# Image 1's crossed halves, the split scaling and the order of bias additions, changed in a state-space kernel

## The chip, the cores and the metric

The kernel runs on one core of a Trainium2 chip. The metric is the device time of one execution in microseconds. Engines: PE (TensorE), DVE (VectorE), ACT (ScalarE), POOL (GpSimd, which also issues the indirect DMAs) and SP (SyncE, which issues the plain DMAs). Each runs its own list of instructions in order; semaphores order them among each other.

## The reference

Input x: 16 images, 256 channels, 32 x 32 places (1024 tokens), float32. Two residual steps follow one another. The first scales each channel by a small gate computed from the mean over the image (a softmax over 8 experts). The second is a selective scan:

```
xz = silu(in_proj_w @ groupnorm(x) + b);  x_ssm, res, gate = split(xz, 3)
xf = silu(conv1d_3taps(x_ssm))                      # depthwise, along the tokens
dt, B, C = split(dbc_w @ xf + dbc_b)                # for each of 2 heads; 8 states
permute the tokens of each head by a score (perm)
h_t = exp(dt A) h_(t-1) + dt B_t x_t;  y_t = C_t h_t + D x_t
undo the permutation
out = x + silu(out_proj_w @ (y * silu(gate) + res) + b)
```

## The kernel before

The 16 images are worked on in 8 phases of two (NB = 2, images 0 and 1 of a phase; 256 channels are CT = 2 tiles of 128). The scan runs by chunks of L = 16 tokens: within a chunk by matrices of weights, across chunks by states. A head's 1024 tokens are 128 places of 8 tokens, one tile of tokens g for each of 8 (NT = 8).

The phases are a pipeline written out by hand: in `cycle(i)` every engine does the scan of phase i, and parts of phases i+1 and i+2. Nothing plans it; each engine's order is the order of the text. For the change these matter:

- **SP, `cycle` (L397).** Loads x of phase i+2 into the buffer that phase i-1 has left (L402), so behind the store of phase i-1's output; stores y of both heads (`store_y`, L384); when phase i+1 is scattered, reads its rows back in token order (`store_c`, `load_rows`, `load_c`); stores the output. `store_y` sends rs to yt_scratch, where one row holds one token of both images. It uses three DMAs for a head: image 0 whole, image 1 in two halves of 64 partitions, each sent to the places of the other half.
- **POOL, `cycle` (L483).** Scales image 0 of phase i+2 (`scale_x`, L432, two instructions, waits for the loaded x and for the phase's parameters); scatters phase i+1's token rows to xt_scratch in scan order (`scatter`, L448, 16 indirect DMAs; the first waits for two of the phase's three bias additions, then for four older things, the ninth for the third addition, L453); scales image 1; waits until the scatters have landed; gathers phase i's y back to image order (`gather`, L469, 8 indirect DMAs a head, waiting for `y_stored`).
- **DVE, `cycle` (L1228).** For head 0 of phase i (from phase 1 on): first half of the scan over the states (`scan`, L1100), the token weights (`token_weights`, L1174), the bias of phase i+1's image 0 and of half of image 1's tiles (`add_bias`, L1042), second half of the scan, the rest of image 1's bias, the block of weights for PE (`weights_block`, L1196), then `carried` (L1116), which waits for PE's `carry` and adds what the other chunks carry in, and `factors` and `token_products` (L1169, two instructions) of head 1. In phase 0 the scan and the block come ahead of the three additions.
- **PE, `cycle` (L1566).** The rows of phase i+1's image 1, two units of `gate`, `carry`, two more units, `within` (L1499, inside the chunks, two halves of four tiles) and `from_states` (L1515) for head 0, the same for head 1, then `project(i + 2, 0)` (L1433, which waits until POOL has scaled image 0 of that phase; 8 matmuls, recorded as 16) and `project(i + 2, 1)` (image 1), `residual`, `turn_back` (L1540, waits for all gathers of a head), `output`.

`within` multiplies 64 x 64 blocks. Image 0's blocks read partitions 0-63 and write 0-63 of a PSUM bank, or 64-127 and 64-127. Image 1's are crossed: they read 0-63 and write 64-127 and the other way round, in a bank of its own. The four are issued one after another for each tile g, after the waits for both banks. The constant table `own` puts what the states add for image 1 in the same crossed places. A float32 matmul is recorded as two.

Of the kernel before, what the change touches and what calls it, by code (L numbers as in the profile page):

```python
# [23 lines left out]
P = 128  # L24
B, C, IMG = 16, 256, 32
N = IMG * IMG
CT = C // P
H, S = 2, 8
E, R = 8, 16
NB = 2  # L30
PH = B // NB
NT = N // P
# [45 lines left out]
def constants():  # L78
# [12 lines left out]
        diag=(r % L) == c[:, :L],  # L91
        block=(r // L) == to_within, behind=(r // L) > to_within, earlier=(r // L) < c[:, :CPT], again=(0 * r + c[:, :H * Q]) % NT > 0, own=(within ^ (image * (CPT // 2))) == c[:, :CPT],
        carry=(image == to_image) & (state == to_state) & (within < to_within),
# [5 lines left out]
def build(nc, x_d, w1g_d, b1g_d, w2_d, b2_d, inw_d, inb_d, dww_d, dwb_d, dbcw_d, dbcb_d, alog_d,  # L99
          alogt_d, dpar_d, mob_d, outw_d, outb_d, const_d, out_d):  # L100
    with ExitStack() as ctx:
# [215 lines left out]
        def _(sp):  # L317
# [66 lines left out]
            def store_y(i, h):  # L384

                sp.wait_ge(r_drained, i * R_U + (h + 1) * 4)

                for b, p0, parts, to in ((0, 0, P, 0), (1, 0, P // 2, P // 2), (1, P // 2, P // 2, 0)):
                    sp.dma_start(bass.AP(yt_d, (h * N + to * NT) * NB * P + b * P, [[NT * NB * P, parts], [NB * P, NT], [1, P]]),
                                 v(rs, h * NT * NB * P + b * P, (NB * P, NT), (1, P), parts=parts, p0=p0)).then_inc(y_stored[h], 16)  # L390

# [31 lines left out]
        def _(pool):  # L423
# [45 lines left out]
            def gather(i, h):  # L469
                hold(y_stored[h], 48 * (i + 1))  # L470
                if h == 0:
# [11 lines left out]
            def cycle(i):  # L483
                if i < PH - 2:
                    scale_x(i + 2, (0,))
                if i < PH - 1:
                    scatter(i + 1)
                if i < PH - 2:
                    scale_x(i + 2, (1,))
                if i < PH - 1:  # L490
                    scattered(i + 1)
                for h in range(H):
                    gather(i, h)
# [44 lines left out]
        def _(act):  # L538
# [174 lines left out]
            def residual(i, par, units=range(E_U)):  # L713
                if not last_phase(i):

                    for h in range(H):
                        act.wait_ge(y_stored[h], 48 * (i + 1))
                elif units[0] == 0:

                    act.wait_ge(rows_scattered, 256 * PH)  # L720
# [90 lines left out]
        def _(dve):  # L811
# [416 lines left out]
            def cycle(i):  # L1228
# [11 lines left out]
                else:  # L1240
                    scan(i, 0, 0)
                    token_weights(i, 0)
                if more:
                    add_bias(i + 1, 0, 0, NT)
                    add_bias(i + 1, 1, 0, BIAS_TILES)
                if not first(i):
                    scan(i, 0, 1)
                if more:
                    add_bias(i + 1, 1, BIAS_TILES, BIAS_TILES)
                if not first(i):  # L1250
                    weights_block(i, 0)
                carried(i, 0)
                factors(i, 1)
# [90 lines left out]
        def _(pe):  # L1344
# [154 lines left out]
            def within(i, h, half, before):  # L1499

                for b in range(NB):
                    pj_slot(2 * half + b, None, None, before)
                if half == 0:
                    pe.wait_ge(mblk_ready, i * H + h + 1)
                for g in range(half * 4, half * 4 + 4):
                    for b in range(NB):


                        for p0 in (0, P // 2):
                            own = dict(parts=P // 2, p0=p0)  # L1510
                            to = dict(parts=P // 2, p0=P // 2 - p0 if b else p0)
                            nc.tensor.matmul(v(pj[2 * half + b], g % 4 * P, (1, P), **to), v(mblk, (b * NT + g) * P // 2, (1, P // 2), **own),
                                             x_rows(h, b, g, **own), start=(g % 4 == 0), stop=False, skip_group_check=True)
# [203 lines left out]
```

## Time and profile before

| | |
|---|---|
| median of 3 runs | 842.26 us (841.2 to 842.28) |
| the profiled execution | 842.28 us, its span 840.5 us |
| mean granted PE clock | 0.939 of full speed |
| busy, share of the span | PE 88%, DVE 71%, ACT 61%, POOL 42% |
| one phase, 1 to 5 | 88.0 us |

The span is the time from the first to the last instruction; the execution's own time is 1.8 us longer. Times in the views are microseconds from the start of the span. A row of a time line may merge instructions of one kind (xN), its duration is from the first's start to the last's end, and the bracket is the idle time of the engine before it and what ended it. In the chain of waits each piece is followed back to what released it. "issue" means that no wait is seen. The table by stage gives for a stretch (from:to) its length, then busy time with the count of records for PE, PE's weight loads, DVE, ACT and POOL, then the granted PE clock as a share of full speed, the busy share of the DMA engines and the GB/s that they moved. Phase i's own part begins on PE with its first chunk sums: phase 1 at 235.3, phase 3 at 411.2, phase 6 at 675.3, phase 7 at 754.0.

### The profile page before, as it was taken

The numbers are of one execution on the slowest core, as the hardware profiler recorded it, in microseconds if no ns is written. First come the engines' busy times: TensorE is split into PE (matmuls) and PEld (weight loads), VectorE is DVE, ScalarE is ACT, GpSimd is POOL, SyncE is SP. The second block draws the span as 40 slices with busy tenths as digits, with TensorE's granted clock in tenths as the row PEclk, the third lists the DMA queues.
The fourth block names the chain that finished last, engine by engine and source line by source line (L and its number), as shares of the span: only waits on it lengthen the run. The fifth ranks groups of instructions, "written<-read, shape, count | busy, mean of one in ns | idle before, by whom it ended". The sixth has DMA issues, their size and how long they took to land.

```text
span 840.5 us, 11680 instructions
## 1 busy us (share of the span) xinstructions
PE 735.4 (88%) x4190; PEld 435.9 (52%) x4190; DVE 592.7 (71%) x1097; ACT 508.6 (61%) x954; POOL 354.4 (42%) x325
## 2 busy tenths in 40 slices
PE   2599867929999999999999999999999999697976
PEld 1356556614566456545755565546654566354642
DVE  5699589624787578957894779577957786378533
ACT  5775745426764875488467756676667764544422
POOL 2295300377038711873087407760577037600330
PEclk9699857969999999999999999999999999998989
DMA  9924550248464937484747564765568434942332
GB/s 329 369 101 165 143 128 1 83 134 212 107 213 144 245 87 246 136 215 120 219 143 189 164 183 156 190 194 131 195 191 213 115 131 142 254 114 87 110 92 100
DMA packets 128539, 136.40 MB, mean 162 GB/s; under 512 B 57305, under 2 KB 107106, under 8 KB 126434
## 3 DMA queue, kind: packets, MB, share of 16 engines
q1 hardware_dynamic: 114448, 99.42, 41.3%
q0 software_dynamic: 12288, 35.80, 13.1%
q10 hardware_dynamic: 1746, 0.45, 0.3%
q8 instruction: 33, 0.54, 0.3%
q14 instruction: 24, 0.20, 0.1%
HBM read 83.08 MB, written 53.61 MB: 163 GB/s over the span
## 4 chain that ended last, share of the span: by engine, by line
POOL 28%; PE 20%; DMA 19%; DVE 15%; issue 13%; ACT 4%; SPq 0%; POOLq 0%; DVEq 0%; ACTq 0%
POOL xt_scratch L462 15%; POOL crow L476 11%; DMA out<-xb 7%; PE pj L1557 7%; PE pj L1429 5%; DMA xb<-in_x 3%; DMA crow<-yt_scratch,idx 3%; DMA xt_scratch<-stage,idx 3%; DVE xf L1040 2%; DVE rs L894 2%; PE tp L1547 2%; POOL xb L443 2%; DMA crow<-cd_scratch 1%; PE tp L1449 1%; DVE xb L1225 1%
## 5 line engine op out<-in xcount | busy, mean ns | idle before, releaser
L1429 PE MATMUL pj<-xb,inw 128*128 128x512 f32 x768 | 350.4, 608 | 21.5 <-POOL xb L443 16.0
L1429 PEld LDWEIGHTS pj<-xb,inw 128*128 128x128 f32 x768 | 144.7, 194 | 187.2 <-issue 155.9
L462 POOL DMA_INDIRECT xt_scratch<-stage,idx x128 | 152.0, 1188 | 80.9 <-issue 73.7
L476 POOL DMA_INDIRECT crow<-yt_scratch,idx x128 | 135.0, 1054 | 109.5 <-DMA yt_scratch<-rs 62.1
L443 POOL TENSOR_SCALAR xb<-xb,pcur 128x1024 f32<-128x1024 f32 x30 | 46.5, 1559 | 257.2 <-DMA xb<-in_x 170.3
L1040 DVE SCALAR_TENSOR_TENSOR xf<-xs,small,xf 128x1024 f32<-128x1024 f32 x64 | 83.9, 1322 | 76.0 <-ACT xf L634 74.5
L1557 PE MATMUL pj<-gt,outw 128*128 128x512 f32 x256 | 118.9, 596 | 0.1
L734 ACT ACTIVATE rs<-pj,small 128x512 f32<-128x512 f32 x64 | 44.2, 694 | 58.1 <-PE pj L1557 58.0
L677 ACT COPY stage<-tp 128x256 f32<-128x256 f32 x128 | 47.8, 374 | 44.9 <-PE tp L1451 42.1
L690 ACT COPY rs<-pj 128x512 f32<-128x512 f32 x64 | 33.0, 600 | 67.7 <-PE pj L1524 67.7
L703 ACT ACTIVATE gt<-pj,pcur 128x512 f32<-128x512 f32 x64 | 41.5, 687 | 46.0 <-PE pj L1429 45.9
L1449 PE MATMUL tp<-dw,xf 128*128 128x162 f32 x256 | 63.3, 331 | 4.8 <-ACT stage L678 3.9
L1557 PEld LDWEIGHTS pj<-gt,outw 128*128 128x128 f32 x256 | 46.6, 192 | 38.2 <-issue 37.4
L1225 DVE SCALAR_TENSOR_TENSOR xb<-xb,pcur,rs 128x1024 f32<-128x1024 f32 x32 | 41.0, 1284 | 35.2 <-ACT rs L734 35.2
L1449 PEld LDWEIGHTS tp<-dw,xf 128*128 128x128 f32 x256 | 46.5, 204 | 36.5 <-issue 26.8
L627 ACT ACTIVATE xs<-pj,pcur 128x512 f32<-128x512 f32 x64 | 41.7, 688 | 37.5 <-PE pj L1429 30.3
L1169 DVE TENSOR_TENSOR big<-big,crow 128x1024 f32<-128x1024 f32 x32 | 60.6, 1938 | 1.1 <-DMA crow<-cd_scratch 1.0
L1451 PE MATMUL tp<-dw,xf 128*128 128x162 f32 x256 | 59.6, 317 | 0.0
L1212 DVE TENSOR_TENSOR gt<-tp,gt 128x512 f32<-128x512 f32 x64 | 41.2, 683 | 25.9 <-PE tp L1547 25.8
L724 ACT ACTIVATE rs<-pj,pcur 128x512 f32<-128x512 f32 x56 | 36.1, 687 | 28.9 <-PE pj L1429 24.7
L1547 PE MATMUL tp<-dw,crow 128*128 128x128 f32 x256 | 36.9, 286 | 15.9 <-DMA crow<-yt_scratch,idx 13.0
L665 ACT ACTIVATE big<-sg,small 128x272 f32<-128x272 f32 x128 | 50.1, 502 | 0.2
(256 smaller groups left out, 1059.0 us busy)
## 6 DMA issues: line engine op xcount, KB each, us to landing
xb<-in_x SPq DMA_DIRECT2D x16, 1024.0 KB, 5.7
xp<-xt_scratch SPq DMA_DIRECT2D x16, 1024.0 KB, 9.6
crow<-cd_scratch SPq DMA_DIRECT2D x16, 1024.0 KB
out<-xb SPq DMA_DIRECT2D x16, 1024.0 KB, 6.4
yt_scratch<-rs SPq DMA_DIRECT2D x16, 512.0 KB, 3.6
yt_scratch<-rs SPq DMA_DIRECT2D x32, 256.0 KB, 5.4
gt<-in_x SPq DMA_DIRECT2D x4, 1024.0 KB, 12.0
big<-in_x SPq DMA_DIRECT2D x4, 1024.0 KB, 13.7
```

The source lines that it names most:

```text
L443: last = nc.gpsimd.tensor_scalar(x_view(par, b, ct), x_view(par, b, ct), params[:, PRM_P + ct:PRM_P + ct + 1], params[:, PRM_B + ct:PRM_B ...
L462: pool.indirect_dma_start(out=xt_d.ap(), out_offset=bass.IndirectOffsetOnAxis(ap=idx[:, k:k + 1], axis=0), in_=v(stage, (nt * H + h) * ROW ...
L476: pool.indirect_dma_start(out=v(crow, k * NB * P, (1, NB * P)), out_offset=None, in_=yt_d.ap()[0:(h + 1) * N], in_offset=bass.IndirectOffs ...
L665: last = nc.scalar.activation(v(big, s * EEW, (1, EEW)), v(sg, 0, (1, EEW)), ACT.Exp, scale=v(small, ANEG + h * S + s, (1, 1)))
L1040: nc.vector.scalar_tensor_tensor(dst, tap(k), wt(k), dst, ALU.mult, ALU.add).then_inc(conv_step[ot], 1)
L1169: nc.vector.tensor_tensor(v(big, W_OFF + b * NT * L, (Q * L, S), (L, NT), (1, L)), v(big, SEG + b * NT * L, (EEW, S), (L, NT), (1, L)), v( ...
L1225: nc.vector.scalar_tensor_tensor(x_view(par, b, ot), x_view(par, b, ot), std, v(rs, (b * CT + ot) * N, (1, N)), ALU.mult, ALU.add).then_in ...
L1429: last = nc.tensor.matmul(o[:, :], v(inw, ct * 3 * C + col + ot * P, (1, P)), x_view(par, b, ct, nt * HALF, HALF), start=(ct == 0), stop=( ...
L1449: nc.tensor.matmul(v(o, 0, (1, P + HK)), tile(0), v(dw, HK, (1, P + HK)), start=True, stop=False, skip_group_check=True)
L1451: nc.tensor.matmul(v(o, P, (1, HK + P)), tile(1), v(dw, 0, (1, HK + P)), start=False, stop=True, skip_group_check=True).then_inc(x_full, 1)
L1547: last = nc.tensor.transpose(v(o, e * P, (1, P)), v(crow, (h * NT + nq * 4 + e) * NB * P + b * P, (1, P)), const("ident"))
L1557: last = nc.tensor.matmul(o[:, :], v(outw, h * C + ot * P, (1, P)), v(gt, (b * CT + h) * N + nt * HALF, (1, HALF)), start=(h == 0), stop=( ...
```

## The change

Four things. `within` writes image 1 to the same halves that it reads, as image 0, and goes through image 0's four tiles first and then image 1's, waiting for each image's bank by itself; the table `own` is no longer crossed. `store_y` becomes one DMA for a head, 128 partitions with 8 KB each, and its semaphore counts 16 instead of 48. POOL scatters phase i+1 ahead of both scalings of phase i+2. DVE does the second half of head 0's scan and the block of weights ahead of the bias additions; image 0's addition comes ahead of `carried`, image 1's two behind it.

```diff
--- before.py
+++ after.py
@@ -89,7 +89,7 @@
         group=((r // 8) == (c // 8)) / 8.0, before=c < r,
         fromstart=(r % L) <= c[:, :L], chunk=(r // L) == c[:, :CPT], causal=((r // L) % (CPT // 2) == (c // L)[:, :P // 2]) & (c[:, :P // 2] % L >= r % L),
         diag=(r % L) == c[:, :L],
-        block=(r // L) == to_within, behind=(r // L) > to_within, earlier=(r // L) < c[:, :CPT], again=(0 * r + c[:, :H * Q]) % NT > 0, own=(within ^ (image * (CPT // 2))) == c[:, :CPT],
+        block=(r // L) == to_within, behind=(r // L) > to_within, earlier=(r // L) < c[:, :CPT], again=(0 * r + c[:, :H * Q]) % NT > 0, own=within == c[:, :CPT],
         carry=(image == to_image) & (state == to_state) & (within < to_within),
         gridcol=np.concatenate([gx.reshape(NT, P).T, gy.reshape(NT, P).T], 1))
     table = np.concatenate([part[k].astype(np.float32) for k in CONST_WIDTHS], 1)
@@ -384,10 +384,8 @@
             def store_y(i, h):
 
                 sp.wait_ge(r_drained, i * R_U + (h + 1) * 4)
-
-                for b, p0, parts, to in ((0, 0, P, 0), (1, 0, P // 2, P // 2), (1, P // 2, P // 2, 0)):
-                    sp.dma_start(bass.AP(yt_d, (h * N + to * NT) * NB * P + b * P, [[NT * NB * P, parts], [NB * P, NT], [1, P]]),
-                                 v(rs, h * NT * NB * P + b * P, (NB * P, NT), (1, P), parts=parts, p0=p0)).then_inc(y_stored[h], 16)
+                sp.dma_start(bass.AP(yt_d, h * N * NB * P, [[NT * NB * P, P], [1, NT * NB * P]]),
+                             v(rs, h * NT * NB * P, (1, NT * NB * P))).then_inc(y_stored[h], 16)
 
             def store_out(i, b):
                 sp.wait_ge(out_ready, (i * NB + b + 1) * CT)
@@ -467,7 +465,7 @@
                 hold(rows_scattered, 256 * (i + 1))
 
             def gather(i, h):
-                hold(y_stored[h], 48 * (i + 1))
+                hold(y_stored[h], 16 * (i + 1))
                 if h == 0:
 
                     hold(w_ready, H * (i + 1))
@@ -481,12 +479,10 @@
                     hold(y_gathered[1], 128 * (i + 1))
 
             def cycle(i):
-                if i < PH - 2:
-                    scale_x(i + 2, (0,))
                 if i < PH - 1:
                     scatter(i + 1)
                 if i < PH - 2:
-                    scale_x(i + 2, (1,))
+                    scale_x(i + 2)
                 if i < PH - 1:
                     scattered(i + 1)
                 for h in range(H):
@@ -714,7 +710,7 @@
                 if not last_phase(i):
 
                     for h in range(H):
-                        act.wait_ge(y_stored[h], 48 * (i + 1))
+                        act.wait_ge(y_stored[h], 16 * (i + 1))
                 elif units[0] == 0:
 
                     act.wait_ge(rows_scattered, 256 * PH)
@@ -1240,16 +1236,14 @@
                 else:
                     scan(i, 0, 0)
                     token_weights(i, 0)
+                    scan(i, 0, 1)
+                    weights_block(i, 0)
                 if more:
                     add_bias(i + 1, 0, 0, NT)
+                carried(i, 0)
+                if more:
                     add_bias(i + 1, 1, 0, BIAS_TILES)
-                if not first(i):
-                    scan(i, 0, 1)
-                if more:
                     add_bias(i + 1, 1, BIAS_TILES, BIAS_TILES)
-                if not first(i):
-                    weights_block(i, 0)
-                carried(i, 0)
                 factors(i, 1)
                 if first(i):
                     rescaled(1)
@@ -1499,17 +1493,14 @@
             def within(i, h, half, before):
 
                 for b in range(NB):
-                    pj_slot(2 * half + b, None, None, before)
-                if half == 0:
-                    pe.wait_ge(mblk_ready, i * H + h + 1)
-                for g in range(half * 4, half * 4 + 4):
-                    for b in range(NB):
-
+                    o = pj_slot(2 * half + b, None, None, before)
+                    if half == 0 and b == 0:
+                        pe.wait_ge(mblk_ready, i * H + h + 1)
+                    for g in range(half * 4, half * 4 + 4):
 
                         for p0 in (0, P // 2):
                             own = dict(parts=P // 2, p0=p0)
-                            to = dict(parts=P // 2, p0=P // 2 - p0 if b else p0)
-                            nc.tensor.matmul(v(pj[2 * half + b], g % 4 * P, (1, P), **to), v(mblk, (b * NT + g) * P // 2, (1, P // 2), **own),
+                            nc.tensor.matmul(v(o, g % 4 * P, (1, P), **own), v(mblk, (b * NT + g) * P // 2, (1, P // 2), **own),
                                              x_rows(h, b, g, **own), start=(g % 4 == 0), stop=False, skip_group_check=True)
 
             def from_states(i, h, half):
```

## Rows read from the trace of the kernel before

**Rows 1.** Table by stage: busy us (records) of each engine, PE clock, DMA; one phase

```profile
403.00:491.00 88.00, 85.25 (x504) 49.78 (x503) 65.79 (x109) 59.31 (x112) 43.25 (x36) 1.00 0.61 176
```

**Rows 2.** The chain that ended last, start us, us, what; store and load

```profile
403.65 12.06 DMA out<-xb
415.72 4.96 DMA xb<-in_x
```

**Rows 3.** Time line, PE, phase 3: start, us, engine line, count, idle before

```profile
419.64 3.60 PE L1429 MATMUL pj<-xb,inw 128*128 128x512 f32 x8
423.07 0.39 PE L1491 MATMUL st<-hs,cm 128*128 128x128 f32 x2
...
428.00 2.30 PE L1512 MATMUL pj<-xp,mblk 64*64 64x128 f32 x64 [1.11 <-ACT gt L703]
...
444.56 2.10 PE L1524 MATMUL pj<-hs,cblk 64*128 64x128 f32 x32 [0.22 <-DVE hs L1122]
446.60 24.30 PE L1429 MATMUL pj<-xb,inw 128*128 128x512 f32 x56
...
476.98 1.09 PE L1547 MATMUL tp<-dw,crow 128*128 128x128 f32 x8 [0.90 <-DMA crow<-yt_scratch,idx]
```

**Rows 4.** Time line, POOL, phase 3

```profile
424.50 1.04 POOL L462 DMA_INDIRECT xt_scratch<-stage,idx  x1 [0.16 <-issue]
...
428.97 3.65 POOL L462 DMA_INDIRECT xt_scratch<-stage,idx  x1 [0.30 <-issue]
...
448.01 0.96 POOL L462 DMA_INDIRECT xt_scratch<-stage,idx  x1 [0.30 <-issue]
...
453.03 1.00 POOL L476 DMA_INDIRECT crow<-yt_scratch,idx  x1 [1.66 <-DMA xt_scratch<-stage,idx]
...
474.14 1.00 POOL L476 DMA_INDIRECT crow<-yt_scratch,idx  x1 [0.30 <-issue]
```

**Rows 5.** Time line, DVE, phase 3

```profile
419.44 0.65 DVE L1046 TENSOR_TENSOR stage<-stage,small 128x272 f32<-128x272 f32 x2
...
423.70 1.89 DVE L1122 SCALAR_TENSOR_TENSOR hs<-st,dcy,hs 128x128 f32<-128x128 f32 x7
...
427.95 3.82 DVE L1169 TENSOR_TENSOR big<-big,crow 128x1024 f32<-128x1024 f32 x2
```

**Rows 6.** Time lines of DVE, POOL and PE, phases 6 and 7

```profile
683.29 0.65 DVE L1046 TENSOR_TENSOR stage<-stage,small 128x272 f32<-128x272 f32 x2
...
685.14 1.02 POOL L462 DMA_INDIRECT xt_scratch<-stage,idx  x1 [33.94 <-issue]
...
720.56 5.40 PE L1429 MATMUL pj<-xb,inw 128*128 128x512 f32 x8 [2.78 <-ACT rs L724]
...
736.36 1.09 PE L1547 MATMUL tp<-dw,crow 128*128 128x128 f32 x8 [2.90 <-DMA crow<-yt_scratch,idx]
...
815.25 3.94 PE L1547 MATMUL tp<-dw,crow 128*128 128x128 f32 x16 [5.68 <-DMA crow<-yt_scratch,idx]
```

**Rows 7.** Groups by line and shape: busy us, mean ns, idle before, releaser

```profile
L703 ACT ACTIVATE gt<-pj,pcur 128x512 f32<-128x512 f32 x64 | 41.5, 687 | 46.0 <-PE pj L1429 45.9
...
L1512 PE MATMUL pj<-xp,mblk 64*64 64x128 f32 x1024 | 38.2, 290 | 12.0 <-ACT gt L703 9.9 <-DVE mblk L1202 1.5
...
L1524 PE MATMUL pj<-hs,cblk 64*128 64x128 f32 x512 | 35.4, 291 | 1.5 <-DVE hs L1122 1.5
```

**Rows 8.** Time lines of PE, DVE and POOL, phase 0

```profile
134.29 0.86 DVE L1046 TENSOR_TENSOR stage<-stage,small 128x272 f32<-128x272 f32 x3
...
159.66 2.37 POOL L443 TENSOR_SCALAR xb<-xb,pcur 128x1024 f32<-128x1024 f32 x2 [67.07 <-DVE pcur L1027]
...
164.73 7.13 PE L1429 MATMUL pj<-xb,inw 128*128 128x512 f32 x16
187.81 19.79 PE L1429 MATMUL pj<-xb,inw 128*128 128x512 f32 x40 [15.95 <-POOL xb L443]
```

**Rows 9.** DMA issues: count, KB each, median us to landing

```profile
yt_scratch<-rs SPq DMA_DIRECT2D x32, 256.0 KB, 5.4
```


## The prediction

> **What bounds the kernel now.** I read the table by stage first, then the waits and the chain, then the time lines of PE, DVE and POOL over one middle phase, and last the first and the last two phases, which differ. Phases 1 to 5 repeat every 88.0 us at full clock, with PE busy for 85.3 of them [rows 1]. PE is therefore nearly the bound, yet the chain does not run through it: it goes through the store of the output (12.1 us) and the load of x behind it (5.0 us) [rows 2], then POOL's scaling of x, its 16 scatters and its 16 gathers, and ends in PE's turn back, which waits 0.90 us for the last gathers [rows 3]. POOL and PE are almost balanced, POOL ahead in the text of the queue, PE ahead in work. So what counts is where POOL's queue puts each thing that PE waits for.
>
> **POOL's order in phases 1 to 5, the largest part.** Before, POOL waits for the loaded x, scales image 0 of phase i+2, scatters phase i+1 from 424.50 to 448.97, scales image 1, and gathers from 453.03 [rows 4]. PE starts to project phase i+2 at 446.60 [rows 3]: image 0 was ready 22 us earlier, image 1 at 451.4, and PE wants it 16 records, 16 x 24.30/56 = 6.9 us, after its start. The change lets POOL scatter first, so image 0 becomes ready only behind all 16 scatters. What matters then is when the first scatter may start.
>
> It starts when two of three bias additions are done (L453). Before, DVE does these two at 419.44, ahead of the second half of the scan [rows 5]. After, image 0's addition stands behind that half and the block of weights, and both of image 1's stand behind `carried`. `carried` waits for PE's carry, which PE issues behind two gate units at 423.07 [rows 3]; its last seven steps end at 423.70 + 1.89 = 425.59 [rows 5]. With one addition (half of 0.65, rounded: 0.3) the second signal comes at about 425.9, against 420.09 before: 5.8 us later. From the signal to POOL's first scatter, an idle POOL took 685.14 - (683.29 + 0.65) = 1.2 us, five waits stand there [rows 6]. First scatter: 427.0 (bounds: 425.9 if the waits cost nothing, 428 if POOL's work slows DVE).
>
> A scatter takes 0.96 us and 0.30 between; 16 of them would be 19.9 us. The row shows 24.5, since some took much longer, one 3.65 us beside DVE's two products L1169 at 427.95 [rows 4, 5]. These products and the next stay in the window, so I keep 24.5 (bounds 19.9 and 26.5). Scaling an image took 2.37 us [rows 8]. Image 0 is scaled by 427.0 + 24.5 + 2.4 = 453.9, that is 7.3 us after PE's start of before.
>
> The Trainium skill says of this lock (SBUF - State Buffer, SBUF: two separate sides) that VectorE and GpSimd share one port pair, whole instruction by whole instruction. By that rule the slow scatters stay, because the same two-input instructions still meet them; a time without the lock is the fast rival below.
>
> **PE's packing.** Before, the four 64x64 quadrants of the array each get one matmul in turn, image 1 crossing over. After, only the two on the diagonal are used, first for image 0, then for image 1. A record of L1512 costs 38.2/1024 = 37 ns of busy time; L1524, whose two halves of the array alternate with the same 128 columns, costs 35.4/512 = 69 ns [rows 7]. I take 69, the nearest: 64 records a head, so 64 x 32 ns = 2.05 us a head, 4.1 a phase. Bounds: 37 (nothing lost) and 138 (the two diagonal tiles don't overlap either: 6.5 us a head, 13 a phase). Splitting the wait for slots by image lets head 0 start one activation earlier (L703 takes 687 ns [rows 7], a little overlapped), so about 0.6 us of its 1.11 us wait; the 0.22 us wait for the states at head 1 goes as well [rows 3]. PE would reach the projection at 446.60 + 4.1 - 0.8 = 449.9. It is not free before 453.9: so 4.0 us of new wait, and the lost packing costs nothing further in these phases, it is inside the 7.3.
>
> The Trainium skill (TensorEngine Tiling (Array Packing), Theoretical Speedup) lets one expect a factor of up to two for each halved dimension; by it a record would cost 75 ns instead of 69 and PE would come 0.8 us later, still inside the wait.
>
> **What follows the stall.** POOL scales image 1 by 456.3, in time for PE (453.9 + 6.9). Gathers: 22.1 us from 453.03 to 475.1 before, the turn back at 476.98 [rows 3, 4]; after, 456.4 + 22.1 + 1.9 = 480.4, while PE arrives at 476.1 + 7.3 = 483.4. That wait of 0.9 goes. The clock: PE waited 2.78 us at 720.56 and then took 5.40 us for 8 records that take 3.60 at 419.64: 1.8 lost. After a wait of 5.68 us, 16 records of the turn back took 3.94, where eight take 1.09 [rows 3, 6]. After 2.90 us at 736.36 eight took 1.09, nothing lost. A stall of 4.0 lies between two that were followed by slow records; I take 2.0 us a phase, bounds 0 and 2.4 (what phase 0 lost, below). Period: 88.0 + 7.3 - 0.9 + 2.0 = 96.4. Five phases: +42.0 us.
>
> **Phase 0 wins.** Here the parameters of the later images come late: POOL waited 67.07 us for them and only then scaled image 0, scattered and scaled image 1; PE stood still for 15.95 us until 187.81, then took 19.79 us for 40 records instead of 40 x 24.30/56 = 17.4 [rows 8]. After, the scatter goes first. Its additions come at about 138 (134.29 before, now behind `carried`), so POOL starts at 139.5 and is done at 164, when the parameters (159.3) have long come; the images are scaled by 166.4 and 168.8. PE gets there at 164.73 + 3 = 167.8 (the packing, part of it under the waits for DVE, and 1.2 us of DVE's own shift). No stall: -16.0 - 2.4 + 3 = -15.4 us. Bounds -18 and -12.
>
> **Phase 6** scatters but scales nothing. POOL started at 685.14 on the additions, and its chain of scatters and gathers ends the phase (PE waited 2.90 us for it at 736.36) [rows 6]. The additions come 5.8 us later, so +5.8; bounds +2 (DMA landing sooner) and +7.
>
> **Phase 7 and the store of y.** Three DMAs of 512 and 256 KB become one of 1 MB with 8 KB in a row. One of the 256 KB parts took 5.4 us to land (median) [rows 9]; SP issues one instruction for three. In phases 0 to 6 the gathers start later than y lands, so it is hidden by the scatters. In phase 7 the last gathers wait for it: I take 2 us off, bounds 0 and 4, against 4.1 of packing less what its waits hide: together +0.5, bounds -1 and +3. The changed constant table costs nothing: same size.
>
> **The sum**, against the profiled execution's own 842.28 us (its span 840.5; the median of the three is 842.26, so the same): 842.3 - 15.4 + 42.0 + 5.8 + 0.5 = 875.2. I say 875.
>
> **Rivals.**
> 1. *The clock holds through the stall.* Everything as above without 2.0 x 5: 865. For it: nothing was lost after the wait of 2.90 us. Against: slow records behind 2.78 and 5.68.
> 2. *The scatters run unhindered: faster.* If POOL needs 19.9 instead of 24.5, image 0 is scaled at 449.3, PE arrives at 449.9 and never stalls. Period 88.0 + 3.3 - 0.9 = 90.4: +12.0; phase 0 -15.4, phase 6 +1.2, phase 7 +0.5: 840.6. If the packing also costs nothing and the waits in front of the first scatter neither, PE starts at about 448.3: +0.8 a phase, phase 0 about -17.5, phase 6 0: 829. It decides from where image 0 is scaled before PE comes; for it, the scatters' place moves against DVE's products by some 2 us; against, the products L1169 (3.8 us) and the 2.3 us one after them stay behind the additions and inside the window.
> 3. *The diagonal tiles do not overlap* (138 ns a record). PE arrives at 446.6 + 13 - 0.8 = 458.8, later than POOL, and is the bound: +11.3 a phase, 57 in five; phase 0 -6, phase 6 +9, phase 7 +9: 911. Against it: in L1512 both halves of the diagonal already write one bank and a record costs 37 ns. For it stands a rule of the Trainium skill (TensorEngine Tiling (Array Packing), Restrictions and Gotchas): row tiles can't write the same PSUM bank at once; 37 ns speaks against it here.
> 4. *The stall is nearer 6 us* (POOL slowed by DVE, a slow start of the queue): 10 us more, 886 to 890.
>
> **Chances.** Forecast 0.60; rival 1 0.18; rival 2 0.10; rival 3 0.04; rival 4 0.08. The forecast's own terms leave about +-8 us (a stall shorter or longer by 1.5 us in five phases). The range from 859 to 886 takes in rival 1 and leaves out rivals 2, 3 and part of 4: 0.2. What this measurement can tell from no change is about 0.2%, 1.7 us. Of rival 2's 0.10, 0.07 is faster, 0.03 within 0.2%. Faster 0.07, same 0.03, slower 0.90.
>
> **What would show it.** In the changed profile: POOL's scatters before both scalings; PE waiting some 4 us for POOL's scaling in each of phases 1 to 5 and not at all in phase 0; no PE wait for the gathers in them; a period near 96.4 between two like rows; the projection's first records slow; L1512's records at some 69 ns. If the first scatter starts at the old place in the phase, my reading of `carried` is wrong; if the period is under 91, the forecast falls.

## The result, and the profile after

The changed kernel takes 863.01 us (median of 4 runs, 861.23 to 865.77), against 841.73 (834.8 to 842.28) for the kernel before in the same comparison: 1.027 times as long, with a 95% interval of 1.0221 to 1.032. The profiled execution took 864.92 us with a span of 863.1, that of before 842.28 with 840.5: 22.6 us more. The forecast was 875 with a range of 859 to 886: slower, by less than forecast.

The two traces are laid beside each other by the marks that the table of before uses, PE's first chunk sums of each phase (us, from the time lines of PE):

| stretch | before | after | difference | forecast |
|---|---|---|---|---|
| start to phase 1 | 235.27 | 223.22 | -12.05 | -15.4 |
| phase 1 | 88.01 | 96.36 | +8.35 | +8.4 |
| phase 2 | 87.96 | 95.58 | +7.62 | +8.4 |
| phase 3 | 88.01 | 95.60 | +7.59 | +8.4 |
| phase 4 | 88.03 | 92.66 | +4.63 | +8.4 |
| phase 5 | 88.01 | 92.64 | +4.63 | +8.4 |
| phase 6 | 78.72 | 84.41 | +5.69 | +5.8 |
| phase 7 to the end | 86.49 | 82.63 | -3.86 | +0.5 |

The loss sits where it was expected, in phases 1 to 5. Phases 4 and 5 lost 3 us less than 2 and 3, and phase 7 gained. First PE, on its time line (start, us, what, count, idle before it); the first five rows answer to the row at 446.60 in [rows 3], where PE did not wait:

```profile
265.14 26.77 PE L1423 MATMUL pj<-xb,inw 128*128 128x512 f32 x56 [4.32 <-POOL xb L441]
361.49 26.00 PE L1423 MATMUL pj<-xb,inw 128*128 128x512 f32 x56 [4.31 <-POOL xb L441]
457.10 26.00 PE L1423 MATMUL pj<-xb,inw 128*128 128x512 f32 x56 [4.34 <-POOL xb L441]
551.45 24.30 PE L1423 MATMUL pj<-xb,inw 128*128 128x512 f32 x56 [3.08 <-POOL xb L441]
644.09 24.30 PE L1423 MATMUL pj<-xb,inw 128*128 128x512 f32 x56 [3.07 <-POOL xb L441]
...
431.30 3.71 PE L1503 MATMUL pj<-xp,mblk 64*64 64x128 f32 x64 [0.49 <-ACT gt L699]
...
482.93 1.04 PE L1538 MATMUL tp<-dw,crow 128*128 128x128 f32 x8
...
799.67 1.96 PE L1503 MATMUL pj<-xp,mblk 64*64 64x128 f32 x32 [1.69 <-ACT gt L699]
...
838.22 1.09 PE L1538 MATMUL tp<-dw,crow 128*128 128x128 f32 x8 [3.15 <-DMA crow<-yt_scratch,idx]
```

In every phase from 1 to 5 PE stands still for POOL's scaling. After the three stalls of 4.3 us the 56 records of the projection took 26.0 to 26.8 us, after the two of 3.1 they took the 24.30 of full clock. The turn back at 482.93 no longer waits. The table by stage (from:to, length, busy us and records of PE, PEld, DVE, ACT and POOL, granted PE clock, DMA share, GB/s) shows the clock in the first 5 us behind each stall (1.00 is the upper of its two levels, 0.50 the lower, and a number between them is the mean of a stretch with both), then phases 3 and 4 as a whole, the first of which answers to [rows 1]:

```profile
265.00:270.00 5.00, 4.86 (x6) 2.19 (x7) 0.00 (x0) 1.50 (x2) 4.41 (x5) 0.50 0.54 94
361.00:366.00 5.00, 4.51 (x7) 1.95 (x8) 0.00 (x0) 1.86 (x3) 4.53 (x5) 0.66 0.57 117
457.10:462.10 5.00, 5.00 (x8) 2.21 (x9) 0.00 (x0) 1.34 (x2) 4.26 (x4) 0.66 0.56 97
551.00:556.00 5.00, 4.55 (x11) 2.16 (x12) 0.00 (x0) 3.82 (x6) 4.53 (x5) 1.00 1.11 230
644.00:649.00 5.00, 4.91 (x12) 2.28 (x13) 0.00 (x0) 3.84 (x6) 4.36 (x5) 1.00 1.05 209
...
415.16:510.76 95.60, 89.92 (x503) 53.71 (x502) 65.38 (x108) 59.64 (x113) 42.88 (x36) 0.98 0.53 162
510.76:603.42 92.66, 88.24 (x504) 53.13 (x503) 65.37 (x108) 59.67 (x113) 41.55 (x36) 1.00 0.55 168
```

Now why POOL is late. DVE's time line in phase 3 (it answers to [rows 5]):

```profile
425.90 0.44 DVE L1042 TENSOR_TENSOR stage<-stage,small 128x272 f32<-128x272 f32 x1
427.42 0.29 DVE L1116 COPY hs<-st 128x128 f32<-128x128 f32 x1 [1.08 <-PE st L1485]
427.62 1.89 DVE L1118 SCALAR_TENSOR_TENSOR hs<-st,dcy,hs 128x128 f32<-128x128 f32 x7
429.43 0.50 DVE L1042 TENSOR_TENSOR stage<-stage,small 128x136 f32<-128x136 f32 x2
...
432.32 3.81 DVE L1165 TENSOR_TENSOR big<-big,crow 128x1024 f32<-128x1024 f32 x2
...
527.92 3.76 DVE L1165 TENSOR_TENSOR big<-big,crow 128x1024 f32<-128x1024 f32 x2
```

And POOL's in phases 3 and 4 and in phases 0, 6 and 7 (beside [rows 4, 6, 8]):

```profile
140.53 0.97 POOL L460 DMA_INDIRECT xt_scratch<-stage,idx  x1 [47.27 <-DVE stage L1042]
...
165.84 4.71 POOL L441 TENSOR_SCALAR xb<-xb,pcur 128x1024 f32<-128x1024 f32 x4
...
430.94 1.02 POOL L460 DMA_INDIRECT xt_scratch<-stage,idx  x1 [43.40 <-DVE stage L1042]
...
454.68 4.72 POOL L441 TENSOR_SCALAR xb<-xb,pcur 128x1024 f32<-128x1024 f32 x4
...
526.54 1.01 POOL L460 DMA_INDIRECT xt_scratch<-stage,idx  x1 [43.38 <-DVE stage L1042]
527.86 0.99 POOL L460 DMA_INDIRECT xt_scratch<-stage,idx  x1 [0.30 <-issue]
529.16 1.54 POOL L460 DMA_INDIRECT xt_scratch<-stage,idx  x1 [0.30 <-issue]
531.00 1.53 POOL L460 DMA_INDIRECT xt_scratch<-stage,idx  x1 [0.30 <-issue]
...
549.03 4.72 POOL L441 TENSOR_SCALAR xb<-xb,pcur 128x1024 f32<-128x1024 f32 x4
...
711.84 1.01 POOL L460 DMA_INDIRECT xt_scratch<-stage,idx  x1 [41.75 <-DVE stage L1042]
```

DVE waits 1.08 us for PE's carry, adds what it carries in, and only then adds the bias that POOL's first scatter waits for: that addition ends about 429.7, the scatter starts at 430.94. POOL sat idle for 43.4 us up to then. 16 scatters later, at 454.68, it scales image 0 (half of 4.72 us, to 457.0), and PE starts at 457.10. In phase 4 the same run of scatters takes 22.5 us (526.54 to 549.03) and not 23.7 (430.94 to 454.68), which makes the stall 3.08 instead of 4.34.

From the page, the groups of instructions that answer to [rows 7] and the DMA row that answers to [rows 9]:

```profile
L1503 PE MATMUL pj<-xp,mblk 64*64 64x128 f32 x1024 | 64.8, 280 | 6.6 <-ACT gt L699 4.6
...
yt_scratch<-rs SPq DMA_DIRECT2D x16, 1024.0 KB, 4.0
```

A record of L1503 costs 64.8/1024 = 63 ns of PE's time, against 37 ns before.

### The profile page after: what moved, and what is told of

Same layout as the page of the kernel before. It is cut to its first block, busy times and chain, and to the rows that moved or that the text cites. A ratio compares the mean times of both kernels' runs of the same rounds, so it can differ in the third digit from the quotient of the medians.

```text
span 863.1 us, 11626 instructions
## 1 busy us (share of the span) xinstructions
PE 759.0 (88%) x4190; PEld 460.8 (53%) x4190; DVE 591.0 (68%) x1097; ACT 510.1 (59%) x954; POOL 351.9 (41%) x325
## 4 chain that ended last, share of the span: by engine, by line
PE 50%; POOL 15%; DVE 10%; ACT 10%; issue 9%; DMA 5%; SPq 0%; ACTq 0%; POOLq 0%; DVEq 0%
PE pj L1423 25%; POOL xt_scratch L460 11%; PE pj L1548 8%; PE tp L1443 5%; PE tp L1445 4%; POOL crow L474 3%; ACT big L661 2%; PE st L1475 2%; ACT xf L637 2%; PE pj L1503 2%; DMA xb<-in_x 2%; PE tp L1538 2%; DVE hs L1118 1%; DMA crow<-cd_scratch 1%; POOL xb L441 1%
## 5 line engine op out<-in xcount | busy, mean ns | idle before, releaser
L1423 PE MATMUL pj<-xb,inw 128*128 128x512 f32 x768 | 351.2, 609 | 19.9 <-POOL xb L441 19.1
L460 POOL DMA_INDIRECT xt_scratch<-stage,idx x128 | 147.1, 1149 | 355.2 <-DVE stage L1042 316.6
L474 POOL DMA_INDIRECT crow<-yt_scratch,idx x128 | 142.9, 1117 | 97.4 <-DMA yt_scratch<-rs 55.5
L673 ACT COPY stage<-tp 128x256 f32<-128x256 f32 x128 | 47.8, 374 | 43.5 <-PE tp L1445 40.6
L1503 PE MATMUL pj<-xp,mblk 64*64 64x128 f32 x1024 | 64.8, 280 | 6.6 <-ACT gt L699 4.6
L1503 PEld LDWEIGHTS pj<-xp,mblk 64*64 64x64 f32 x1024 | 58.3, 138 | 19.4 <-ACT gt L699 9.8
## 6 DMA issues: line engine op xcount, KB each, us to landing
xp<-xt_scratch SPq DMA_DIRECT2D x16, 1024.0 KB, 10.1
```

Source lines behind the costliest of these rows:

```text
L460: pool.indirect_dma_start(out=xt_d.ap(), out_offset=bass.IndirectOffsetOnAxis(ap=idx[:, k:k + 1], axis=0), in_=v(stage, (nt * H + h) * ROW ...
L474: pool.indirect_dma_start(out=v(crow, k * NB * P, (1, NB * P)), out_offset=None, in_=yt_d.ap()[0:(h + 1) * N], in_offset=bass.IndirectOffs ...
L673: nc.scalar.copy(v(stage, o + b * P, (ROW, H), (1, P)), v(tp[nt % 2], 0, (P + HK, H), (1, P)))
L1423: last = nc.tensor.matmul(o[:, :], v(inw, ct * 3 * C + col + ot * P, (1, P)), x_view(par, b, ct, nt * HALF, HALF), start=(ct == 0), stop=( ...
L1503: nc.tensor.matmul(v(o, g % 4 * P, (1, P), **own), v(mblk, (b * NT + g) * P // 2, (1, P // 2), **own), x_rows(h, b, g, **own), start=(g % ...
```

## The experiments

Theory 1, the forecast's: the bias additions behind `carried` hold back the scatters, these hold back the scaling, which POOL now does behind them, and PE stalls for it. Theory 2: what costs is the lost packing of image 1's matmuls (with the layout of the store); the rest is noise beside it. Three parts of the change can be undone one by one (DVE's order; POOL's order; packing, table and store together), so the first six runs fill the table of all eight combinations. Ratios are against the kernel before in the same comparison; its medians were 839.8 (the first four runs), 839.6 (the next four) and 840.6 (the last two). The diffs here are shortened: they leave out the `if` lines around the calls and the counts of the semaphore that follow a changed number of stores.

**Undo DVE's order in the kernel after.**

```diff
 token_weights(i, 0)
-scan(i, 0, 1); weights_block(i, 0)
 add_bias(i + 1, 0, 0, NT)
-carried(i, 0)
 add_bias(i + 1, 1, 0, BIAS_TILES)
+scan(i, 0, 1)
 add_bias(i + 1, 1, BIAS_TILES, BIAS_TILES)
+weights_block(i, 0); carried(i, 0)
```

> The changed kernel with DVE's bias additions back at their old place (before the second half of the scan). Theory 1 (the late scaling behind late scatters sets phases 1 to 5): the first scatter starts 5 to 6 us earlier in the phase, image 0 is scaled before PE arrives, PE's stall of 3.1 to 4.3 us for POOL's scaling goes in phases 1 to 5, period 90 to 91 instead of 92.6 to 95.6, phase 6 back to about 79: 835 to 841 us. Theory 2 (the lost packing of the four quadrants is the cause): PE has the same work, so the time stays at 860 or above.

Measured: 829.66 us (828.75 to 830.67), 0.9871 of before [0.9832, 0.9909]; 33 us less than the kernel after. No PE wait for POOL's scaling is left in any phase, and the period is 89.5 us in all five. The first scatter of phase 3 starts 10.1 us after the mark (408.86 - 398.78) instead of 15.8. The total is 5 us below the expected range: the period came out shorter than the 90 to 91 us expected, and phase 0 gained another 5 us (-17.1 against -12.0), which was not expected at all.

**Undo POOL's order in the kernel after.**

```diff
+scale_x(i + 2, (0,))
 scatter(i + 1)
-scale_x(i + 2)
+scale_x(i + 2, (1,))
```

> The changed kernel with POOL's old order (image 0 scaled ahead of the scatters). Theory 1: no PE stall on the scaling in phases 1 to 5, but the scatters still start late; period about 90.4; phase 0 loses its gain, PE stalls there some 16 to 20 us again; phase 6 as in the changed kernel: about 860 us, so the two effects nearly cancel. Theory 2: 863 plus the 16 us of phase 0: about 878.

Measured: 848.45 us (847.69 to 851.51), ratio 1.0101 [1.0062, 1.014], some 12 below what was expected. The reason is in the table by stage of phase 3:

```profile
416.32:505.82 89.50, 88.17 (x503) 53.13 (x503) 65.31 (x108) 59.30 (x113) 40.48 (x36) 1.00 0.57 173
```

PE is busy for 88.2 of 89.5 us: the late additions cost nothing here in phases 1 to 5, since image 0 is already scaled when PE wants it, and the gathers end in time. The time expected would need the delay to come back further on; in this packing it does not.

**Undo packing, table and store in the kernel after** (the lines of the diff for `own`, `within` and `store_y`, back to the old text).

> The changed kernel with the crossed halves, the old loop and the three stores of y put back; the two changes of order stay. Theory 1: the packing is hidden under POOL in phases 1 to 6, PE only waits longer for the scaling (6 to 8 us), the clock falls after each stall; phases 1 to 5 at 95 to 96, phase 7 loses its gain of 3.9: 863 to 871 us, not faster than the changed kernel. Theory 2: 4 us of PE in each of 8 phases come back: about 832.

Measured: 867.01 us (865.24 to 869.43), ratio 1.0309 [1.0267, 1.0351]. Packing the matmuls again makes the changed kernel no faster. PE arrives earlier and waits longer: its stalls for POOL's scaling are 5.2 to 6.5 us, and behind every one of the five the records are slow, as in phase 3:

```profile
452.93 26.86 PE L1424 MATMUL pj<-xb,inw 128*128 128x512 f32 x56 [5.24 <-POOL xb L442]
```

So phases 1 to 5 together take 6.6 us more than in the kernel after, where two of the five stalls cost no clock. Theory 2 falls here.

**The same parts one by one, in the kernel before.** Only POOL's new order:

```diff
-scale_x(i + 2, (0,))
 scatter(i + 1)
-scale_x(i + 2, (1,))
+scale_x(i + 2)
```

> The kernel of before with nothing changed but POOL's order (all scatters ahead of both scalings). Theory 1: phase 0 gains about 18 us; in phases 1 to 5 the scatters start at once when the early additions are done, image 0 is scaled some 1.6 us after PE arrives, the wait of 0.9 for the gathers goes: period 88 to 89.5; in sum 824 to 831 us, faster. Theory 2 makes the same of it within a few us. A theory in which scaling behind the scatters costs a full stall by itself: 850 or more.

Measured: 823.13 us (822.61 to 826.34), ratio 0.9807 [0.9765, 0.9848]. Phase 0 shortens by 16.9 us, phases 1 to 5 by nothing (439.98 against 440.02 in sum). PE's wait for POOL's scaling is 1.0 us in three of them and costs no clock; phase 3:

```profile
430.53 24.30 PE L1427 MATMUL pj<-xb,inw 128*128 128x512 f32 x56 [0.98 <-POOL xb L443]
```

Only the new `own`, `within` and `store_y`:

> The kernel of before with only the packing given up and y stored by one DMA a head. Theory 1: here nothing hides it: PE arrives 3.3 us later at the projection, the wait of 0.9 for the gathers goes, period about 90.4 in phases 1 to 5 (+12 us), phase 0 about +3, phase 6 +0 to +2, phase 7 about -4: 850 to 856 us. If the packing were free (rival): 838.

Measured: 845.98 us (845.13 to 846.63), ratio 1.0084 [1.0056, 1.0111]. The period is 89.52 us: +1.5 in each of five phases, where +2.4 was expected, so the total is 4 us below the expected range. Phase 7 is 4.1 us shorter.

Only DVE's new order:

> The kernel of before with only the bias additions moved. Theory 1: the scatters start at 427 instead of 424.5 in the phase, the gathers land 1.5 to 2.5 us later, PE's wait for them grows from 0.9 to 2.5 to 3.5: period 90 to 90.5 (+10 to +12), phase 6 +5.8, phase 0 about +1: 857 to 861 us.

Measured: 863.86 us (858.76 to 868.05), ratio 1.0289 [1.0227, 1.0351]. The periods are 90.2 to 92.3 us, phase 6 is 6.5 us longer; the total is 3 us above the expected range. Here the delay does come back at the turn back. POOL's time line in phase 2 (the last scatter, the scaling of image 1, the first gather), and PE's turn back:

```profile
363.11 0.96 POOL L462 DMA_INDIRECT xt_scratch<-stage,idx  x1 [0.30 <-issue]
364.12 2.37 POOL L443 TENSOR_SCALAR xb<-xb,pcur 128x1024 f32<-128x1024 f32 x2
369.69 1.08 POOL L476 DMA_INDIRECT crow<-yt_scratch,idx  x1 [3.21 <-DMA xt_scratch<-stage,idx]
...
392.81 1.09 PE L1545 MATMUL tp<-dw,crow 128*128 128x128 f32 x8 [2.10 <-DMA crow<-yt_scratch,idx]
```

That wait is 1.9 to 2.1 us in each of the five phases (0.8 to 0.9 before), and the granted clock over the 7 us from that turn back on was 0.76, 0.64, 1.00, 0.76 and 0.63, so a part of the +15.5 is the clock, which the expectation had not counted.

Together, in us (the two untouched corners, before and after, from their own comparison):

| POOL's order | DVE's order | packing, store | total | phase 0 | phases 1 to 5 | phase 6 | phase 7 |
|---|---|---|---|---|---|---|---|
| old | old | old | 841.7 | 0 | 0 | 0 | 0 |
| new | old | old | 823.1 | -16.9 | 0.0 | -0.6 | -2.1 |
| old | new | old | 863.9 | -0.3 | +15.5 | +6.5 | -0.6 |
| old | old | new | 846.0 | -0.7 | +7.6 | +0.3 | -4.1 |
| new | new | old | 867.0 | -16.5 | +39.4 | +4.0 | -0.6 |
| old | new | new | 848.5 | +1.4 | +7.5 | +5.6 | -5.9 |
| new | old | new | 829.7 | -17.1 | +7.5 | +0.1 | -4.4 |
| new | new | new | 863.0 | -12.0 | +32.8 | +5.7 | -3.9 |

The columns by phase are differences from the kernel before between the marks, of one profiled execution each ("phase 0" from the first chunk sums of all to phase 1, so without the -0.3 to +1.7 us by which these moved themselves). The parts do not add. Over phases 1 to 5 in the new packing either order alone is as good as none (+7.5 with the one, +7.5 with the other, +7.6 with neither); both together cost +32.8. The first rests on image 0 being scaled ahead of the scatters, the second on the scatters starting early. There either is cover enough; without both, PE waits. In the old packing only the early additions are: the scaling ahead of the scatters does not keep the late additions from costing 15.5.

**How far behind `carried`?** One of the two additions for image 1 is moved ahead of it again, in the kernel after:

```diff
 add_bias(i + 1, 0, 0, NT)
+add_bias(i + 1, 1, 0, BIAS_TILES)
 carried(i, 0)
-add_bias(i + 1, 1, 0, BIAS_TILES)
 add_bias(i + 1, 1, BIAS_TILES, BIAS_TILES)
```

> The kernel after with one of the two additions for image 1 moved back ahead of carried, which is all that POOL's first scatter waits for. Theory 1 (the additions behind carried set the first scatter, and through 16 scatters the scaling that PE waits for): in phase 3 the second addition ended about 429.75 and would end about 426.25; the first scatter comes 3.4 us earlier against PE's own work, the stall for POOL's scaling falls from 4.3 and 3.1 to about 1 us or less, too short to cost clock, so the period is 89.9 to 90.9 instead of 92.6 to 96.4: 17 to 23 us less in five phases, 3 less in phase 6 and nothing else: 837 to 844. Rival (that the additions stand behind the second half of the scan and the block of weights is what costs, or the ninth scatter's wait for the third addition takes over): the period stays above 92 and the total at 855 or more.

Measured: 836.78 us (834.48 to 839.3), ratio 0.9948 [0.9923, 0.9974]. Moving one addition of 0.25 us gives back 26 us of the total (by the medians of different comparisons), and turns the slower kernel into one faster than before. PE's and POOL's time lines of this run:

```profile
411.71 1.01 POOL L460 DMA_INDIRECT xt_scratch<-stage,idx  x1 [40.22 <-issue]
...
417.07 3.64 POOL L460 DMA_INDIRECT xt_scratch<-stage,idx  x1 [0.30 <-issue]
...
438.51 24.30 PE L1423 MATMUL pj<-xb,inw 128*128 128x512 f32 x56 [1.79 <-POOL xb L441]
...
529.90 24.30 PE L1423 MATMUL pj<-xb,inw 128*128 128x512 f32 x56 [1.80 <-POOL xb L441]
```

The first scatter comes 12.60 us after the phase's mark (399.11), in the kernel after 15.78 (430.94 - 415.16): 3.2 earlier. The stalls are 0.5 us in three phases and 1.8 in two, none costs clock, and the periods are 90.1 to 91.4. That the one addition which releases POOL stands behind a wait for PE costs most: 26 of the 33 us between the kernel after and the run with DVE's old order. What is left, 7 us (836.78 against 829.66), is the price of the additions' place behind the second half of the scan and the block of weights, and of the third one behind `carried`.

**The store of y apart from the packing.** In the kernel after, three DMAs a head as before, but not crossed:

```diff
-sp.dma_start(bass.AP(yt_d, h * N * NB * P, [[NT * NB * P, P], [1, NT * NB * P]]),
-             v(rs, h * NT * NB * P, (1, NT * NB * P))).then_inc(y_stored[h], 16)
+for b, p0 in ((0, 0), (1, 0), (1, P // 2)):
+    parts = P if b == 0 else P // 2
+    sp.dma_start(bass.AP(yt_d, (h * N + p0 * NT) * NB * P + b * P, [[NT * NB * P, parts], [NB * P, NT], [1, P]]),
+                 v(rs, h * NT * NB * P + b * P, (NB * P, NT), (1, P), parts=parts, p0=p0)).then_inc(y_stored[h], 16)
```

> The changed kernel with y stored by three DMAs again, uncrossed. If the store matters only in the last phase: within 3 us of the changed kernel (863 to 866), the gathers of the last phase start 0 to 2.5 us later after the last eviction. If the gain of 3.9 us in phase 7 comes from the single store, phase 7 goes from 82.6 back towards 86.5; if it comes from PE's clock (a wait of 1.7 instead of 3.2 us in the middle of the inner products), phase 7 stays at 82.6 to 84.

Measured: 866.0 us (865.14 to 867.12), ratio 1.0323 [1.0285, 1.0362], 3.0 us above the kernel after by the medians of different comparisons. The last turn back waits 4.38 us here and 3.15 in the kernel after, so the single store saves 1.2 us of wait in phase 7. That is not all that made phase 7 shorter: in this run too the phase is 3.3 us shorter than before (83.22 us, as the clock's theory had it). PE's time line in this run:

```profile
362.03 24.30 PE L1425 MATMUL pj<-xb,inw 128*128 128x512 f32 x56 [3.10 <-POOL xb L443]
454.73 26.00 PE L1425 MATMUL pj<-xb,inw 128*128 128x512 f32 x56 [3.11 <-POOL xb L443]
644.69 27.18 PE L1425 MATMUL pj<-xb,inw 128*128 128x512 f32 x56 [3.10 <-POOL xb L443]
...
837.32 1.14 PE L1540 MATMUL tp<-dw,crow 128*128 128x128 f32 x8 [4.38 <-DMA crow<-yt_scratch,idx]
```

And the table by stage for the 5 us behind each of these three stalls:

```profile
362.00:367.00 5.00, 4.97 (x12) 2.34 (x13) 0.00 (x0) 3.81 (x6) 4.31 (x4) 1.00 0.98 215
454.70:459.70 5.00, 4.97 (x8) 2.19 (x9) 0.00 (x0) 2.60 (x4) 4.31 (x4) 0.66 0.98 212
644.70:649.70 5.00, 5.00 (x6) 2.17 (x7) 0.00 (x0) 2.57 (x3) 4.27 (x4) 0.50 0.95 208
```

Three stalls of the same 3.1 us, and a granted clock of 1.00, 0.66 and 0.50 behind them. A fourth one of 3.11 us, in the phase that starts at 508.40, had 0.50 behind it as well (56 records in 27.17 us). The stall of phase 1 was 4.37 us.

**Why does the late bias cost 15.5 us in the old packing and nothing in the new?** With POOL's old order the gathers of the one wait 3.1 to 3.4 us for the scatters to land, and those of the other 0.16 to 0.25. The kernel after with POOL's old order and the three uncrossed stores tells the store from the rest:

> The kernel after with two things put back: POOL's order of before, and y stored in three DMAs for a head (not crossed). The run with only POOL's order put back had a period of 89.5 us in phases 1 to 5 and took 848.45; the kernel before with only DVE's order of after had 90.2 to 92.3 and took 863.86. Both have the same orders on POOL and DVE; they differ in PE's packing and in the store of y. In the second POOL waited 3.21 us for its scatters to land before the first gather (from its scaling of image 1 on), in the first 0.16. Theory A (the three stores slow the landing of the scatters): the gathers again wait some 3 us, PE's turn back waits for the last of them, the period is 91 to 93, phase 6 82 or more, the total 856 to 862. Theory B (it is PE's packing, by the clock or by what it does to DVE's time): nothing changes, the period stays 89.5, the total 847 to 850.

Measured: 851.88 us (845.87 to 854.54), ratio 1.011 [1.0073, 1.0147]; the period is 89.5 us in all five phases, and the first gather of phase 3 waits 0.21 us:

```profile
455.64 1.00 POOL L476 DMA_INDIRECT crow<-yt_scratch,idx  x1 [0.21 <-issue]
```

So the number of stores is not the cause (theory A falls). The total is 2 us above theory B's range, with phase 7 at 86.25 us here against 80.58 with the single store. What remains of what was looked at is that packed matmuls bring head 1's y earlier: where the gathers wait, its store starts 2.8 us ahead of the end of the last scatter (454.7 and 457.5, phase 3), where they don't, 0.7 ahead (452.4 and 453.1). That it rides ahead of the last scatters on the DMA engines fits, but was only argued; the crossing of the halves was not told from the time of the store.

**A version of my own.** In the kernel before, phase 0 scatters first and scales behind it; the later phases issue eight of the 16 scatters, scale image 0, issue the other eight and scale image 1. DVE's order and the packing stay as before.

```diff
-scale_x(i + 2, (0,))
-scatter(i + 1)
-scale_x(i + 2, (1,))
+scatter(i + 1, range(0, BIAS_TILES))
+if i > 0: scale_x(i + 2, (0,))
+scatter(i + 1, range(BIAS_TILES, NT))
+scale_x(i + 2, (1,) if i else range(NB))
```

> A version of its own: the kernel of before (packing, early bias additions, three stores), POOL with all scatters first in phase 0, and from phase 1 on eight scatters, then the scaling of image 0, the other eight, then image 1. Theory 1: phase 0 gains 18 us; from phase 1 on the scatters no longer wait for the store of the output and the load of x, image 0 is still scaled 10 us before PE wants it, the gathers land 1.5 to 3 us earlier, PE's wait of 0.9 goes: period 87.1; 817 to 822 us, faster than both kernels.

Measured: 821.25 us (820.56 to 826.58), ratio 0.9804 [0.9754, 0.9854]. It beats both kernels, but is not told from the run with only POOL's new order (823.13): that one's three stalls of 1.0 us are gone, but its periods (88.4 in three phases, 87.4 in two) are no longer than the 88.4 of all five here. The expected period of 87.1 did not come: with image 0 scaled in time and no wait for the gathers left, phases 1 to 5 are still 0.4 us longer each than before, and why was not looked into. The gain of both is phase 0: -16.9 and -17.2 us.

## Why the prediction was right, and where its terms missed

- **POOL's first scatter in phases 1 to 5: held.** Forecast 427.0, that is 15.76 us after the phase's mark (411.24); measured 15.78. The second addition ended 14.5 us after the mark (forecast 14.7), and the 1.2 us from the signal to an idle POOL came again. The run with one addition moved shows that this is the cause.
- **The length of the scatters: mis-sized.** Forecast 24.5 us, measured 23.7 in phase 3 and 22.5 in phase 4. Image 0 was scaled 41.9 us after the mark in phase 3 (forecast 42.7) and 40.6 in phase 4. I had kept the sum of a row in which a scatter took 3.65 us beside DVE's two products. In phase 3 of after one took 3.41. In phase 4 the slow ones took 1.54 and 1.53. Rival 2 needed 19.9 us; the shortest run in phases 1 to 5 was 22.5. The second product began 0.6 us after the start of the scatter in both phases (434.2 against 433.56, 529.8 against 529.16); the scatter of phase 3 ended only 0.8 us after the second product (436.97), that of phase 4 ended 0.9 us after the first (530.70). So where the products stand against the scatters does not tell the two apart, and what does stays open. The Trainium skill (SBUF - State Buffer, SBUF: two separate sides) says that the pair is held for a whole instruction; the trace agrees in that these three scatters end 0.8 to 0.9 us behind the end of one of the products, a little less than a scatter takes alone (0.96).
- **The packing: mis-sized.** Forecast 69 ns a record, measured 63 over the whole run (37 before). By PE's busy time in the run with only POOL's order undone the price is 88.17 - 85.25 = 2.9 us a phase (forecast 4.1); with the waits that go it made the period 1.5 us longer where PE is the bound. Within the stall it was hidden, as forecast: taking it out again made the total no smaller. With it the stalls were 3.1 to 4.3 us and the clock held behind two of five; without it they were 5.2 to 6.5 and it held behind none. The forecast did not have that. The Trainium skill (TensorEngine Tiling (Array Packing), Theoretical Speedup) gives up to a factor of two for each small dimension; by that four tiles may give up to twice what two give, and the trace stays within it: 63/37 is 1.7. Rival 3 (138 ns) fell with it.
- **The clock: mis-sized.** Forecast 2.0 us in each of five; it was 2.5, 1.7, 1.7, 0 and 0, together 5.9 instead of 10. This and the shorter run of scatters make the sum 32.8 instead of 42.0: 4.1 from the clock, 6.1 from PE starting earlier (three times 0.7, twice 2.0), less 0.2 a phase that I can't place. That phase 1 took 96.36 us, just the 96.4 forecast, is luck: PE started 0.7 us earlier there and lost 0.5 more by the clock. Rival 1 (nothing lost) was true of two phases.
- **The turn back: held.** No wait for the gathers in phases 1 to 5 (482.93 has none).
- **Phase 0: mis-sized.** -12.05 instead of -15.4. The stall of 15.95 us is gone. But the parameters came 4.0 us later (163.14 against 159.16), and between 152 and 165 the granted clock was 0.71. With DVE's old order phase 1 began 15.5 us earlier than before, with one addition moved 16.4, so having both behind `carried` cost 3 to 4 us here too. It did so only in the new packing: in the old one, with POOL's new order, phase 1 began at 219.55 with both behind and at 218.31 with none. Nor is it always the parameters: in the kernel after with three uncrossed stores these came at 159.77, but PE then waited 3.24 us for POOL's scaling at 170.32, and phase 0 gained 10.6. What lowers the clock there was not tested.
- **Phase 6: the size held, in part by luck.** +5.69 against +5.8. The first scatter came 5.9 us later after the mark (15.78 against 9.85), as forecast. But POOL then waited 4.74 us for the scatters to land, against 2.52 before, and the turn back came 22.6 us after the first gather, against 24.6; the two nearly cancel, and neither was forecast. The runs with both additions behind `carried` lose 1.9 to 6.5 here, and the others at most 0.6.
- **Phase 7: the step on the packing and the store missed its sign.** Forecast +0.5, measured -3.9. The store saved 1.2 us of wait, not 2. What I left out is the clock: before, the phase had waits of 3.23 and 5.68 us with slow records behind them (the first in the row below, the second in [rows 6]); after, waits of 1.69 and 3.15, and the first eight records of the turn back took 1.09 us, the next eight 1.71. In the first 25 us of the phase the granted clock was 0.93, against 0.81. Over all runs the phase was 3.9 to 5.9 us shorter than before with the single store, and 0.2 to 3.4 with three stores. Two pairs of runs, one profiled execution each, tell the clock from the store. The two runs with three uncrossed stores have the same instructions in this phase; one took 83.22 us with a granted clock of 1.00 in its first 25 us, the other 86.25 with 0.80: 3.0 us go with the clock. The run with only POOL's order undone had 1.00 too and the single store, and took 80.58: 2.6 us less than the 83.22, of which the wait ahead of the last turn back is 1.2. The row of before with the first wait:

```profile
773.70 1.99 PE L1512 MATMUL pj<-xp,mblk 64*64 64x128 f32 x32 [3.23 <-ACT gt L703]
```

- **The sum.** 875.2 became 864.9 in the profiled execution by +3.3 (phase 0), -9.2 (phases 1 to 5), -0.1 and -4.4 (phases 6 and 7). The direction and the mechanism of phases 1 to 5 held; the size was 10 us too large, within the range. The interval of this comparison is some 0.5% to either side, not the 0.2% that I had set for telling a change from none.

## What to carry to other kernels

When an instruction releases another engine, ask what stands ahead of it in its own queue: a 0.25 us addition moved behind a wait for PE started 24 us of scatters 3.2 us late and cost 26 us in all, although DVE had time to spare. Two reorderings that are each harmless, as these were in the new packing, can be the only cover for each other; before both are moved, ask of each wait which of them hides it, and measure the parts apart. Here the reordering of POOL's queue was worth 17 us by itself, and was lost in the sum.

## What the runs showed of the hardware

Stalls of the same length did not cost the same. Behind four PE stalls of 3.10, 3.11, 3.11 and 3.10 us in one execution the granted clock over the next 5 us was 1.00, 0.66, 0.50 and 0.50, and the same 56 matmul records took 24.30, 26.00, 27.17 and 27.18 us. Behind two of 3.08 and 3.07 in another it stayed at 1.00; behind the five of up to 1.8 us in the run with one addition moved it stayed at 1.00 as well; behind the three of 4.3 us in the kernel after it fell each time, to 0.50 and 0.66, and behind the five of 5.2 to 6.5 us in the run with the old packing to 0.50 and 0.55. So in this kernel a stall of about 3 us on PE has to be priced from 0 to 3 us more than its length. I had not expected one length to give both ends.

Diagonal 64 x 64 tiles of one PSUM bank, read from two halves of the rows, cost 58 to 63 ns a float32 record (3.71 us for 64 at 431.30), four tiles in two banks 37. Records of the turn back, which use the whole array and have as many columns (128), take 136 ns (1.09 us for eight). So two tiles overlap each other, but four fill the array better. What sharing one bank costs by itself was not measured: no run put the two diagonal tiles in two banks.
